# Score products of an attention kernel from two fp32r parts in 32-row tiles of TensorE

### What does this kernel compute?

```python
x = x + 0.5 * ffn(layernorm(x))
x = x + attn(layernorm(x))
x = x + 0.5 * ffn(layernorm(x))

def attn(x):                        # H = 16 heads of DH = 8 channels
    q, k, v = split(x @ Wqkv.T)     # to (b, H, T, DH)
    q = cos * q + rotate_half(q) * sin
    k = cos * k + rotate_half(k) * sin
    scores = where(causal, q @ k.T / sqrt(DH), -inf)
    return (softmax(scores) @ v) @ Wo.T

def ffn(x):                         # top 2 of 8 experts
    score = x @ W_gate + b_gate
    w = top_2_scores_as_weights(score)
    return sum_e w[e] * (relu(x @ W1[e] + b1[e]) @ W2[e] + b2[e])
```

### What does the change do?

Queries and keys are split in two fp32r parts instead of three bf16 parts. A stack holds three products of parts (high by high, low by high, high by low) in 24 rows, and two more rows carry the two parts of the maximum in the products for the exponentials. The stack of step t of a sequence lies in partitions 32t to 32t + 25, so its matmuls contract over 24 or 26 rows of one 32-row tile of the array. The stacks are loaded by four transfers a step instead of eight. The split of the maxima becomes two GpSimd operations instead of four, and that of queries and keys one copy and one subtraction each. The padding rows, the bf16 identity and the third part go away; they are left out of the diff below.

```diff
 EPS = 1e-5
 SCALE = 1.0 / float(np.sqrt(DH))
 GATE_PAD = 32
-PARTS = 3
-ROWS = PARTS * PARTS * DH
-MAX_ROW = 96
+PARTS = 2
+PRODUCTS = 3
+ROWS = PRODUCTS * DH
+TILE = 32
 HG = 4
 STEPS = H // HG
 VW = DH + 1
...
         weight_parts = sb("weight_parts", [P, C, 2, 2, E])
         weight_t = sb("weight_t", [P, P], F32R)
         acc = sb("acc", [P, C, D])
-        qk_parts = sb("qk_parts", [P, 2, PARTS, T], BF16)
+        qk_parts = sb("qk_parts", [P, 2, PARTS, T], F32R)
         v_all = sb("v_all", [P, B, C, H, VW])
         v_win = sb("v_win", [P, 2, C, H, VW])
-        qst = [sb(f"qst{i}", [P, H, T], BF16) for i in range(2)]
-        kst = [sb(f"kst{i}", [P, H, T], BF16) for i in range(2)]
+        qst = [sb(f"qst{i}", [P, HG, T], F32R) for i in range(2)]
+        kst = [sb(f"kst{i}", [P, HG, T], F32R) for i in range(2)]
+        minus_one = sb("minus_one", [PARTS, HG * T])
         prob = [sb(f"prob{i}", [P, BANKS * T]) for i in range(2)]
 
-        rot_a, rot_b, qk, qk_rest = (prob[0][:, n * 2 * T:(n + 1) * 2 * T].rearrange("p (n t) -> p n t", n=2) for n in range(4))
+        rot_a, rot_b, qk = (prob[0][:, n * 2 * T:(n + 1) * 2 * T].rearrange("p (n t) -> p n t", n=2) for n in range(3))
 
         hidden = [sb(f"hidden{i}", [P, T])[:] for i in range(2)] + [prob[0][:, 8 * T:9 * T]]
         LAG = 2
...
                 def rows(n, a0, a1, r):
                     src = parts_d[b, n, a0:a1, :, heads, :] if isinstance(b, int) else \
                         parts_d[bass.ds(b, 1), n, a0:a1, :, heads, :].rearrange("o a d h t -> (o a) d h t")
-                    dst = (qst, kst)[n][par][r * DH:(r + a1 - a0) * DH, heads, :]
-                    sp.dma_start(dst.rearrange("r h t -> r (h t)"),
+                    dst = (qst, kst)[n][par][TILE * t + r * DH:TILE * t + (r + a1 - a0) * DH, :, :]
+                    sp.dma_start(dst.rearrange("r h t -> r (h t)").bitcast(F32),
                                  src.rearrange("a d h t -> (a d) (h t)")).then_inc(stacked[par][t], 16)
-                for c in range(PARTS):
-                    rows(1, 0, PARTS, c * PARTS)
-                    rows(0, c, PARTS, c * PARTS)
-                    if c:
-                        rows(0, 0, c, c * PARTS + PARTS - c)
+                rows(1, 0, PARTS, 0)
+                rows(0, 0, 1, 0)
+                rows(0, 0, PARTS, 1)
+                rows(1, 0, 1, PARTS)
 
             def load_max(half, par, t):
 
                 sp.wait_ge(max_sb, STEPS * (2 * half + par) + t + 1)
-                sp.dma_start(qst[par][MAX_ROW:MAX_ROW + PARTS, HG * t:HG * t + HG, :].rearrange("r h (c t) -> r (h c) t", c=C),
+                sp.dma_start(qst[par][TILE * t + ROWS:TILE * t + ROWS + PARTS, :, :].rearrange("r h (c t) -> r (h c) t", c=C).bitcast(F32),
                              max_t[:]).then_inc(max_in[par][t], 16)
 
 
             store_parts(0, B - 4)
-            sp.wait_ge(pad_rows, 16 * 4)
+            sp.wait_ge(pad_rows, 16 * 2 * STEPS)
             for b in range(2):
                 for t in range(STEPS):
                     load_stack(b, b, t)
...
                 pe.wait_ge(s_taken, n + 1 + S_FREE - S_SINCE[k])
                 pair, kk = divmod(k, 5)
                 for hh, i, col in S_BANKS[kk]:
-                    h, width = HG * t + 2 * pair + hh, (i + 1) * P
-                    last = nc.tensor.matmul(sm[S_USES[k]][:, col:col + width], qst[par][0:MAX_ROW, h, i * P:(i + 1) * P],
-                                            kst[par][0:MAX_ROW, h, 0:width], start=True, stop=True)
+                    h, width = 2 * pair + hh, (i + 1) * P
+                    rows = slice(TILE * t, TILE * t + ROWS)
+                    last = nc.tensor.matmul(sm[S_USES[k]][:, col:col + width], qst[par][rows, h, i * P:(i + 1) * P],
+                                            kst[par][rows, h, 0:width], start=True, stop=True)
                 last.then_inc(s_psum, 1)
 
             def max_transpose(half, par, t):
...
                 pe.wait_ge(max_split, step + 3)
                 pe.wait_ge(max_sb, step)
                 settled(pe)
-                nc.tensor.transpose(t0[0:MAX_N, 0:P // 2].bitcast(BF16),
-                                    max_parts[:, t % 2].rearrange("p a n -> p (a n)"), ident_bf[:]).then_inc(max_psum, 1)
+                nc.tensor.transpose(t0[0:MAX_N, 0:P], max_parts[:, t % 2].rearrange("p a n -> p (a n)"),
+                                    ident[:]).then_inc(max_psum, 1)
 
             def st_bank(half, par, t, k):
 
...
                 pe.wait_ge(st_taken, SEQ_BANKS * (2 * half + par) + BANKS * t + k + 1)
                 pair, kk = divmod(k, 5)
                 for hh, j, col, width in ST_BANKS[kk]:
-                    h = HG * t + 2 * pair + hh
-                    last = nc.tensor.matmul(st[k % 2][:, col:col + width], kst[par][:, h, j * P:(j + 1) * P],
-                                            qst[par][:, h, j * P:T], start=True, stop=True)
+                    h, rows = 2 * pair + hh, slice(TILE * t, TILE * t + ROWS + PARTS)
+                    last = nc.tensor.matmul(st[k % 2][:, col:col + width], kst[par][rows, h, j * P:(j + 1) * P],
+                                            qst[par][rows, h, j * P:T], start=True, stop=True)
                 last.then_inc(st_psum, 1)
 
             def weighted(half, par, t, j):
...
                 nc.scalar.copy(v_all[:, bass.ds(j, 1), :, :, 0:DH].rearrange("p o c h d -> p (o c) h d"),
                                tb[:, :].rearrange("p (c h d) -> p c h d", c=C, h=H)).then_inc(v_taken, 1)
 
-            def first_part(j, n):
+            def hi_part(j, n):
                 act.wait_ge(rotated, 2 * j + n + 1)
                 act.wait_ge(parts_stored, j * PART_STORES)
-                nc.scalar.copy(qk_parts[:, n, 0, :], qk[:, n]).then_inc(part1, 1)
-
-            def second_part(j, n):
-                act.wait_ge(rest1, 2 * j + n + 1)
-                nc.scalar.copy(qk_parts[:, n, 1, :], qk_rest[:, n]).then_inc(part2, 1)
+                nc.scalar.copy(qk_parts[:, n, 0, :], qk[:, n]).then_inc(part_hi, 1)
 
             def relu(f, g, e):
 
...
                     if has_qkv and e == 4:
                         take_xt_a(g - 1)
                 if has_qkv:
-                    first_part(g - 1, 0)
+                    hi_part(g - 1, 0)
                     take_values(g - 1)
-                    second_part(g - 1, 0)
-                    first_part(g - 1, 1)
+                    hi_part(g - 1, 1)
 
             for f in range(2):
                 act.sem_inc(ffn[f]["h"], 2)
...
                     pool.wait_ge(qk_taken, 2 * j + n + 2)
                     nc.gpsimd.tensor_tensor(qk[:, n], rot_a[:, n], rot_b[:, n], ALU.add).then_inc(rotated, 1)
 
-                def first_rest(n):
-                    pool.wait_ge(part1, 2 * j + n + 1)
-                    nc.gpsimd.tensor_tensor(qk_rest[:, n], qk[:, n], qk_parts[:, n, 0, :], ALU.subtract).then_inc(rest1, 1)
-
-                def second_rest(n):
-                    pool.wait_ge(part2, 2 * j + n + 1)
-                    nc.gpsimd.tensor_tensor(qk_parts[:, n, 2, :], qk_rest[:, n], qk_parts[:, n, 1, :], ALU.subtract).then_inc(part3, 1)
+                def lo_part_qk(n):
+                    pool.wait_ge(part_hi, 2 * j + n + 1)
+                    nc.gpsimd.tensor_tensor(qk_parts[:, n, 1, :], qk[:, n], qk_parts[:, n, 0, :].bitcast(F32),
+                                            ALU.subtract).then_inc(part_lo, 1)
                 sum_products(0)
                 between()
-                first_rest(0)
+                lo_part_qk(0)
                 sum_products(1)
-                second_rest(0)
-                first_rest(1)
-                second_rest(1)
+                lo_part_qk(1)
 
             nc.gpsimd.memset(minus_half[:], -0.5).then_inc(set_up, 1)
             pool.wait_ge(set_up, 1)
             nc.gpsimd.memset(b2_raw, 0.0).then_inc(padded, 1)
+            nc.gpsimd.memset(minus_one[:], -1.0).then_inc(ones_ready, 1)
 
             nc.gpsimd.memset(v_all[:, :, :, :, DH:VW].rearrange("p b c h o -> p (b c h o)"), 1.0).then_inc(set_up, 1)
             pool.sem_inc(max_split, 2)
...
             def split_maxima(half, par, t):
 
                 step = STEPS * (2 * half + par) + t
-                m, rest, parts = row_max[:, t % 2], max_rest[:, t % 2], max_parts[:, t % 2]
+                m, parts = row_max[:, t % 2], max_parts[:, t % 2]
                 pool.wait_ge(s_taken, BANKS * step + BANKS + S_FREE)
                 pool.wait_ge(max_psum, step + 1)
                 settled(pool)
-                nc.gpsimd.tensor_copy(parts[:, 0], m).then_inc(split_step, 1)
-                pool.wait_ge(split_step, 3 * step + 1)
-                nc.gpsimd.tensor_tensor(rest, m, parts[:, 0], ALU.subtract).then_inc(split_step, 1)
-                pool.wait_ge(split_step, 3 * step + 2)
-                settled(pool)
-                nc.gpsimd.tensor_copy(parts[:, 1], rest).then_inc(split_step, 1)
```

(49 more changed lines are left out.)

### Where does the old version spend its time?

One profiled execution on the slowest core, in us unless ns is written; L12 is line 12 of the kernel. 1 busy time (PEld: TensorE's weight loads), 2 busy tenths in 40 slices (PEclk: granted clock), 3 DMA queues, 4 the chain that ended last, 5 costly groups with the idle time before them and its releaser, 6 DMA issues.

```text
span 638.4 us, 15622 instructions
## 1 busy us (share of the span) xinstructions
PE 575.3 (90%) x4144; PEld 362.8 (57%) x4144; DVE 528.7 (83%) x2248; ACT 367.4 (58%) x708; POOL 242.7 (38%) x495
## 2 busy tenths in 40 slices
PE   2998988988977699999989998999997899999997
PEld 1877867866864234444334443344433388888786
DVE  4789889889887899898968987899895168888886
ACT  3554645545531467776656767567675755555552
POOL 2126535635543554544433444345343411111110
PEclk9998988988996699999989999899998999999999
DMA  8921011065065113323222223233000000000001
GB/s 238 215 61 50 2 49 49 0 134 113 0 139 110 51 43 75 78 77 77 54 63 59 66 65 76 46 69 76 2 3 2 3 0 18 18 16 16 16 18 33
DMA packets 27052, 36.38 MB, mean 57 GB/s; under 512 B 6680, under 2 KB 21016, under 8 KB 26776
## 3 DMA queue, kind: packets, MB, share of 16 engines
q1 hardware_dynamic: 24632, 34.70, 22.7%
q10 hardware_dynamic: 2368, 1.12, 0.6%
HBM read 27.02 MB, written 8.39 MB: 55 GB/s over the span
## 4 chain that ended last, share of the span: by engine, by line
PE 63%; DVE 21%; issue 9%; ACT 4%; DVEq 1%; DMA 1%; POOL 0%; SPq 0%; ACTq 0%; POOLq 0%
PE bank L348 13%; PE bank L474 11%; PE bank L460 10%; PE bank L440 9%; PE bank L334 4%; PE bank L335 4%; PE bank L336 4%; DVE bank L952 4%; PE bank L313 3%; DVE acc L873 3%; ACT prob L690 2%; DVE hit L832 2%; PE bank L484 2%; DVE row_max L952 2%; DVE x L873 1%
## 5 line engine op out<-in xcount | busy, mean ns | idle before, releaser
L952 DVE CUSTOM_DVE_ANT_0 bank<-bank,mask 128x512 f32<-128x512 f32 (+3 forms) x512 | 237.7, 521 | 29.4 <-PE bank L440 20.3
L690 ACT ACTIVATE prob<-bank 128x512 f32<-128x512 f32 x320 | 178.0, 597 | 90.9 <-PE bank L460 86.4
L1103 POOL TENSOR_SCALAR_AFFINE_SELECT prob<-prob 128x256 f32<-128x256 f32 x256 | 99.7, 406 | 152.6 <-ACT prob L690 151.7
L440 PE MATMUL bank<-kst,qst 96*128 96x512 bf16 (+3 forms) x512 | 127.1, 313 | 16.7 <-DVE row_max L952 11.5
L873 DVE SCALAR_TENSOR_TENSOR acc<-bank,weight,acc 128x128 f32<-128x128 f32 x384 | 111.3, 344 | 28.2 <-PE bank L348 26.1
L460 PE MATMUL bank<-qst,kst 128*128 128x512 bf16 (+3 forms) x512 | 125.7, 308 | 5.3 <-ACT prob L690 4.8
L348 PEld LDWEIGHTS bank<-w,hidden 128*128 128x128 f32 x768 | 99.8, 194 | 9.9 <-issue 2.2
L348 PE MATMUL bank<-w,hidden 128*128 128x128 f32 x768 | 103.4, 279 | 0.4 <-DVE acc L873 0.4
L614 ACT ACTIVATE hidden<-bank,b 128x512 f32<-128x512 f32 x96 | 65.7, 690 | 65.4 <-PE bank L336 65.3
L474 PE MATMUL bank<-prob,v_win 128*9 128x512 f32 (+3 forms) x1024 | 94.4, 443 | 0.0
L460 PEld LDWEIGHTS bank<-qst,kst 128*128 128x128 bf16 x512 | 40.8, 98 | 86.0 <-ACT prob L690 55.6
(11 more groups left out here) (99 smaller groups left out, 722.1 us busy)
## 6 DMA issues: line engine op xcount, KB each, us to landing
kst<-qk_parts_dram SPq DMA_DIRECT2D x96, 96.0 KB
qk_parts_dram<-qk_parts SPq DMA_DIRECT2D x48, 128.0 KB, 2.3
qst<-qk_parts_dram SPq DMA_DIRECT2D x64, 64.0 KB
qst<-qk_parts_dram SPq DMA_DIRECT2D x32, 96.0 KB
qst<-qk_parts_dram SPq DMA_DIRECT2D x64, 32.0 KB
out<-x SPq DMA_DIRECT2D x8, 256.0 KB, 2.3
qst<-in_pad SPq DMA_DIRECT2D x2, 896.0 KB
kst<-in_pad SPq DMA_DIRECT2D x2, 896.0 KB
```

The lines of the kernel that those rows point to most:

```text
L440: last = nc.tensor.matmul(sm[S_USES[k]][:, col:col + width], qst[par][0:MAX_ROW, h, i * P:(i + 1) * P], kst[par][0:MAX_ROW, h, 0:width], s ...
L690: nc.scalar.activation(prob[t % 2][:, k * T:(k + 1) * T], st[k % 2][:, :], ACT.Exp, scale=SCALE).then_inc(st_taken, 1)
L952: last = nc.vector.tensor_tensor_reduce(out=scores, in0=scores, in1=mask[:, T - width:T], scale=1.0, scalar=NEG, op0=ALU.add, op1=ALU.max, ...
L1103: nc.gpsimd.affine_select(out=out, in_=out, compare_op=ALU.is_ge, fill=0.0, base=0, pattern=pattern, channel_multiplier=-1).then_inc(causa ...
```

### How fast was the old version?

| What | us |
|---|---|
| median of 3 runs | 636.27 |
| lowest and highest run | 635.59, 637.55 |
| span of the profiled execution | 638.4 |
| TensorE busy (matmuls) | 575.3 (90%) |
| VectorE busy | 528.7 (83%) |
| ScalarE busy | 367.4 (58%) |
| GpSimd busy | 242.7 (38%) |

### Did it help?

Change in run time: +18.0%.

| | before | after |
|---|---|---|
| median, us | 636.91 (4 runs) | 750.21 (4 runs) |
| lowest and highest run, us | 635.59, 639.51 | 747.38, 756.11 |
| span of the profiled execution, us | 638.4 | 745.7 (its own time 747.38) |
| mean granted clock of TensorE | 0.962 | 0.734 |
| exponentials, first to last start, us | 216.4 to 508.2 | 208.5 to 613.2 |

The changed kernel is slower: its time is 1.1798 times that of before, 95% interval 1.1737 to 1.1858. The forecast was 620 us.

The account below looks back on a forecast made before the run. The prediction took TensorE to lead attention narrowly, VectorE close behind. From 636 us it subtracted 8 us in attention (0.25 us a step, 32 steps) and 8 us in the first feed-forward stage: 620 us, range 596 to 656.

Parts of the forecast that it names:

- TensorE leads narrowly in the attention stage: Attention stage: TensorE busy 92.89 of 100 us, VectorE 85.94; a free TensorE saves at most about a seventh of some 290 us.
- The failed step: Attention score products: one column per cycle of 2.4 GHz, 10,240 columns in about 4.3 us a step; net gain 0.25 us.
- the way to slower that I named: Attention: no tile overlap, slower narrow fp32r products, drains at shape changes; 1.2 us more a step, 666 us; slower: chance 0.24.
- overlap in different row tiles: Attention: products of maxima and exponentials, two or three steps apart, can overlap; half of the possible 2.1 us a step taken.
- The fp32r weight loads at 0.5 us a step: Attention: dearer loads stretch products of 128 columns from 0.05 to 0.11 us, 8 times a step: 0.5 us more.
- The changes of the array's shape at 0.3 us a step: Attention: more changes of the array's shape cost 0.3 us a step, set against the overlap gain.
- 8 us come back in the first feed-forward stage: First feed-forward stage: GpSimd loses two subtractions a batch, freeing small VectorE operations; about 1.2 us for each of seven batches.

### Why was the prediction wrong?

The forecast was 620 us, between 596 and 656; measured were 750.21 us against 636.91 us. The main cause is TensorE's clock in the attention stage. The score products of the change use 24 and 26 rows of the array, and with them the granted clock is 0.50 from 300 to 400 us, the lower level of 1.2 GHz, where it was 0.98 before. In the changed kernel with constant operands, products of 64 rows in 64-row tiles took 641.14 us at a clock of 0.93, and products of 24 and 26 rows in 32-row tiles 754.33 us at 0.50: 113 us, as much as the whole measured loss (750.21 - 636.91 = 113.3 us). The kernel before with its bf16 products cut to 24 and 26 rows took 824.04 us at a clock of 0.53.

Point by point:

- That TensorE leads narrowly in the attention stage, with VectorE close behind, held. That made the stage open to a slower TensorE and gave a faster one little to win. I used only the second half of that.
- The failed step: the sum was made at 2.4 GHz throughout. It took columns per cycle at that clock for products that leave most rows of the array unused, and even the way to slower that I named (666 us: no overlap, slow narrow products, drains) kept that clock. The traces put the low clock in its place: exponentials spread over 404.7 us instead of 291.8 us. From 235 to 300 us the clock was 0.59, where it was 1.00 before the change, and it came back to 0.99 from 650 us on, with the 128-row products of the second feed-forward stage.
- That the products for the maxima and those for the exponentials overlap in different row tiles held: such a pair starts within 0.01 us of each other. The gain was put at 1.05 us a step, half of what is possible, and no run isolates it. Where the clock is up, two products of 512 columns take 0.33 us together in tiles of 64 rows, where two bf16 products on the whole array take 0.44 us, one behind the other. Over the stage, fp32r in tiles of 64 rows took 304.3 us and fp32r on the whole array 316.2 us, 0.37 us a step; that is what overlap leaves after the changes of shape below, and the pair also differs in its clock (0.93 against 0.98), transfers and GpSimd operations. 0.33 us is one product's 0.21 us and a load's 0.11 us, as if a load did not hide behind the product ahead in its own tile; that reading was not tested. With bf16 parts in 32-row tiles, the quickest such pairs took 0.23 us together.
- The fp32r weight loads at 0.5 us a step were the right term and too small: with the score products in fp32r on the whole array, at the old clock of 0.98, the stage took 24.4 us longer, 0.76 us a step.
- The changes of the array's shape at 0.3 us a step were too small as well, if not the cause of the loss. With the clock up, in tiles of 64 rows, passing through the four whole-array transposes of a step alone took 0.35 us more than before (0.97 instead of 0.61 us from the start of one score product to the next). That kernel changes shape as often as the changed one and still takes only 641.14 us.
- That 8 us come back in the first feed-forward stage, as GpSimd holds up small VectorE operations, held: the exponentials start 7.9 us earlier, and the small operations shrank from 3.04 to 1.55 us together. The traces bear out the reason: in both kernels each VectorE operation of this group that took 0.9 us or more ended some 0.05 us after a GpSimd operation beside it, and the one with none beside it any more took 0.17 us instead of 1.00 us.

So with the clock nearly held up, in 64-row tiles, a change of this form was worth about nothing (641.14 us against 639.39 us, ratio 0.9989 to 1.0070): 9.4 us won ahead of attention (exponentials from 207.0 us instead of 216.4 us), 12.5 us lost in it (304.3 - 291.8).

The Trainium skill (TensorE: Matmul & The Clock Gate, What's actually happening) says that the gate goes by how busy the array has lately been. Read by the busy rows of this profile the rule would have misled: TensorE stands at 99.42 of 100 us busy with a clock of 0.50, and at 92.89 of 100 us with 0.98. The runs show that the height of the products counts as well. The same page (Why this matters for your kernels) says that a product of 32 rows takes the time of one of 128 rows, and that the gain lies in tiles side by side; here the products of 24 and 26 rows, one behind the other, took 0.40 to 0.42 us for 512 columns instead of 0.21 us, as they brought the clock down.

Three things stay open. With two bf16 parts in the same 32-row tiles the clock was 0.77 and the time 658.28 us, 92 us below the fp32r version, while on the whole array fp32r leaves the clock at 0.98. So in these tiles few rows pull the clock lower with fp32r than with bf16, and no run here shows why. Second, no run has few rows in a taller tile, so whether the rows in use or the height of the tile counts is not shown. Third, the number of rows does not settle the clock alone: the kernel before, with 96 and 128 rows, once took 782.16 us at a mean clock of 0.658 where its twelve other executions of that set had 0.961 to 0.969, and the changed kernel with a whole-array product added to every bank ran at 0.96 from 280 to 480 us and at 0.50 from 490 to 570 us.

### What carries over to other kernels?

Before cutting a product's contraction to a small row tile, ask what holds TensorE's clock up in that stage, and price the case in which everything on TensorE there, the untouched products too, takes up to twice the time (here a column took one cycle of 1.2 instead of 2.4 GHz). Look at the granted clock first when a TensorE-bound stage gets slower: a busy share of 99% at a clock of 0.50 is not a full engine. Where a second engine is close behind TensorE, a change to TensorE has much to lose and little to win.

### What did the runs show of the hardware?

- Rows of the score products and the clock, from 300 to 400 us: 96 and 128 rows 0.98, with bf16 and with fp32r; two overlapping tiles of 64 rows 0.93 (fp32r); two overlapping tiles of 24 and 26 rows 0.50 with fp32r and 0.77 with bf16; 24 and 26 rows one behind the other, bf16, 0.53.
- Products next to the slow ones pay as well: the weighted values, untouched by the change (128 rows, 512 columns), took a mean of 1041 ns instead of 603 ns from 240 us to the end of attention.
- On the whole array at the high clock, a product of 128 columns is followed by the next score product after 60 ns with fp32r and 59 ns with bf16 (medians of the starts, 300 to 500 us). What fp32r costs more is the weight load, 192 ns against 98 ns; it shows behind the wider products, 227 ns against 165 ns for 384 columns.
- A whole-array product of 512 columns between row-tiled ones costs 0.43 us of TensorE at a clock of 0.96, twice its columns. Four whole-array transposes between score products cost 0.35 us more when those lie in 64-row tiles.
